# Gated product kept in PSUM, row maxima in two groups of 32 rows, another opening of the first cross attention, and other orders of steps

### What is the reference?

```python
def cross_attention_0(x, ctx):            # D=256, 16 heads of 64, LayerNorm of x first
    q, k, v = norm(x) @ w_q, ctx @ w_k, ctx @ w_v
    return x + softmax(q k^T / 8) v @ w_out + b_out

def feed_forward_2(x):                    # 6 times over, 16 heads of 64, windows of 64 tokens
    x = local_attention(rotary(l2norm(q)), rotary(l2norm(k)), v) @ Wo + x
    a, gate = split(layernorm(x) @ W1 + b1)         # 682 each
    x = (a * gelu(gate)) @ W2 + b2 + x
```

### What does the change do?

The gated product is written over the product of the up projection in PSUM, where the two instructions that split it read it; before, it was written to SBUF. `up` and `exact.0` now wait for the split (`g_ready`) and not for the product (`hidden`).

The maxima of the even heads (a2 = 0) go to rows 0 to 3 and those of the odd heads to rows 32 to 35; a `shift` matmul takes 4 rows, where it took 128.

In the first cross attention the load of `w_q` is issued ahead of the second chunk of x; its split is cut in two halves which come before the scaling of x, the keys go to two banks of their own, fifteen warm-up matmuls come ahead of them and two (were ten) ahead of the queries, and GpSimd's split of `w_out` waits until x is split.

All four order lists of the transformer are replaced: the same steps, other places.

```diff
-WARM = {... "l0x": (10, 4, 3, 6, 4, 5), ...}
+WARM = {... "l0x": (2, 4, 3, 6, 4, 5, 15), ...}
...
-    KF = max(1, NC * KEYS // BANK)
+    KF = 2 if SPLIT else 1
+    KEY_BANKS = (4, 1) if SPLIT else (2,)
...
-        lead = [("mean", 0)]
-        for n in range(KF):
-            lead.append(("key", 0, n))
-        lead.append(("var", 0))
-        lead += [("val_in", 0), ("scale", 0)]
-        lead.append(("warm", 0, FREE_BANK, W_XN))
+        if SPLIT:
+            pe_lead = [("mean", 0), ("warm", 0, FREE_BANK, WARM[name][6]), ("key", 0, 0), ("var", 0), ("key", 0, 1), ("val_in", 0)]
+            dve_lead = [("mean", 0), ("query_weights", 0, 0), ("scale", 0), ("query_weights", 0, 1), ("split", 0), ("key", 0, 0), ("key", 0, 1)]
+            act_lead = [("mean", 0), ("query_weights", 0, 0), ("query_weights", 0, 1), ("var", 0), ("split", 0), ("val_in", 0)]
...
+                    pool.wait_ge(xn_split.sem, xn_split.at(0, 1))
                     pool.wait_ge(loaded.sem, W.n_loads)
...
     PE_ORDERS = {
         "even": (
-            "exact.0 shift.0 rough.3 exact.1 shift.1 values.0 maxturn.1 exact.2 shift.2 values.1 exact.3 outturn.0 shift.3 values.2 "
+            "exact.0 shift.0 rough.3 exact.1 values.0 shift.1 exact.2 maxturn.1 values.1 shift.2 exact.3 shift.3 outturn.0 values.2 "
...
-        mtok = s.sb("max_by_token", [P, 2, NT, 8])
+        HR = 32 + NQ
+        mtok = s.sb("max_by_token", [P, 2, NT, HR])
...
-                        head = 2 * (QP * q + i) + a2
-                        ins = pe.matmul(ps[:, EXACT_BANKS[q % 2][a2], i * T + first:(i + 1) * T], minus[:, head % 8, :], mT[:, head // 8, first:T],
-                                        start=False, stop=i == QP - 1)
+                        heads = slice(32 * a2, 32 * a2 + NQ)
+                        ins = pe.matmul(ps[:, EXACT_BANKS[q % 2][a2], i * T + first:(i + 1) * T], minus[heads, QP * (q % 2) + i, :],
+                                        mT[heads, q // 2, first:T], start=False, stop=i == QP - 1)
...
-                    pe.wait_ge(hidden.sem, hidden.at(it, f - 1))
+                    pe.wait_ge(g_ready.sem, g_ready.at(it, f - 1))
...
-                side, product = T if f < NF - 1 else 0, gate[0:rows, f % 2, new:T]
-                dve.scalar_tensor_tensor(out=product, in0=ps[0:rows, f % 2, side + new:side + T], scalar=b1[0:rows, 0, f:f + 1],
-                                         in1=product, op0=ALU.add, op1=ALU.mult).then_inc(hidden.sem, 1)
+                side = T if f < NF - 1 else 0
+                product = ps[0:rows, f % 2, side + new:side + T]
+                dve.scalar_tensor_tensor(out=product, in0=product, scalar=b1[0:rows, 0, f:f + 1], in1=gate[0:rows, f % 2, new:T],
+                                         op0=ALU.add, op1=ALU.mult).then_inc(hidden.sem, 1)
                 dve.wait_ge(hidden.sem, hidden.at(it, f + 1))
                 high(g[0:rows, f % 2, new:T], product).then_inc(g_high.sem, 1)
```

More of the change, by code:

```diff
@@ L25 @@
 BANK = 512
-WARM = {"start": 10, "l0f": (4, 6, 7), "l1f": (5, 12, 4, 8, 12, 6, 4), "l3f": (5, 6, 8), "l0x": (10, 4, 3, 6, 4, 5), "l1x": (3, 2, 2, 3, 3, 3), "l2f": (10, 6, 13), "l2x": (3, 2, 2, 3, 3, 3), "l3x": (3, 2, 2, 3, 3, 3)}
+WARM = {"start": 10, "l0f": (4, 6, 7), "l1f": (5, 12, 4, 8, 12, 6, 4), "l3f": (5, 6, 8), "l0x": (2, 4, 3, 6, 4, 5, 15), "l1x": (3, 2, 2, 3, 3, 3), "l2f": (10, 6, 13), "l2x": (3, 2, 2, 3, 3, 3), "l3x": (3, 2, 2, 3, 3, 3)}
 def upper(x):
@@ L184, in load_keys, with load_queries @@
             sp.dma_start(self.wk[0:rows, k, :], self.w["wk"][k * P:k * P + rows, :]).then_inc(self.wk_loaded.sem, 16)
+    def load_queries(self, sp):
+        sp.dma_start(self.wq[:, :, :], self.w["wq"].rearrange("(k p) n -> p k n", p=P)).then_inc(self.wq_loaded.sem, 16)
     def load_others(self, sp):
         w = self.w
-        sp.dma_start(self.wq[:, :, :], w["wq"].rearrange("(k p) n -> p k n", p=P)).then_inc(self.wq_loaded.sem, 16)
         for k, rows in CK:
@@ L204, in load @@
         self.load_keys(sp)
+        self.load_queries(sp)
         self.load_others(sp)
@@ L436, in cross_attention @@
     HF = 4 if ffn else 0
-    W_XN, W_CHUNK, W_SHIFT, W_XN_NEXT, W_TURN, W_OUT = WARM[name]
+    W_XN, W_CHUNK, W_SHIFT, W_XN_NEXT, W_TURN, W_OUT = WARM[name][:6]
     FREE_BANK, QUERY_BANK, TAIL_BANK = 0, 2, 4
+    KEY_BANKS = (4, 1) if SPLIT else (2,)
     ST_BANKS = (6, 7, 4, 5)
@@ L464, in cross_attention @@
             oT_low = s.sb("outT_low", [P, NC, T], BF16)
-        wq_high_ready, wq_split, wo_high_ready, wo_split = s.sig("wq_high_ready"), s.sig("wq_split"), s.sig("wo_high_ready"), s.sig("wo_split")
+        wq_high_ready, wq_split, wo_high_ready, wo_split = s.sig("wq_high_ready", KD), s.sig("wq_split", KD), s.sig("wo_high_ready"), s.sig("wo_split")
         xn_high_ready, xn_split, ot_high = s.sig("xn_high_ready"), s.sig("xn_split"), s.sig("outT_high_ready", NC)
@@ L530, in tail @@
             return order + [("update", b)]
-        lead = [("mean", 0)]
-        for n in range(KF):
-            lead.append(("key", 0, n))
-        lead.append(("var", 0))
-        lead += [("val_in", 0), ("scale", 0)]
-        lead.append(("warm", 0, FREE_BANK, W_XN))
+        if SPLIT:
+            pe_lead = [("mean", 0), ("warm", 0, FREE_BANK, WARM[name][6]), ("key", 0, 0), ("var", 0), ("key", 0, 1), ("val_in", 0)]
+            dve_lead = [("mean", 0), ("query_weights", 0, 0), ("scale", 0), ("query_weights", 0, 1), ("split", 0), ("key", 0, 0), ("key", 0, 1)]
+            act_lead = [("mean", 0), ("query_weights", 0, 0), ("query_weights", 0, 1), ("var", 0), ("split", 0), ("val_in", 0)]
+        else:
+            pe_lead = dve_lead = act_lead = [("mean", 0), ("key", 0, 0), ("var", 0), ("val_in", 0), ("scale", 0)]
+        lead = [("warm", 0, FREE_BANK, W_XN)]
         lead += [("query", 0, c) for c in range(NC)] + [("mean", 1)] * (B > 1)
@@ L542, in cross_attention @@
             lead.append(("chunk", 0, n))
-        lead += [("var", 1)] * (B > 1) + [("exact", 0, 0), ("maxturn", 0)] + [("scale", 1)] * (B > 1)
+        lead += [("var", 1)] * (B > 1) + [("exact", 0, 0), ("maxturn", 0)] + [("scale", 1), ("split", 1)] * (B > 1)
         order = lead
@@ L581, in key @@
                     pe.wait_ge(wk_loaded.sem, 32)
-                if n >= 2:
-                    pe.wait_ge(k_taken.sem, n - 1)
                 for i in range(KC):
@@ L587, in key @@
                     for k, rows in CK:
-                        ins = pe.matmul(ps[:, 2 + n % 2, i * KEYS:(i + 1) * KEYS], wk[0:rows, k, c * P:(c + 1) * P],
+                        ins = pe.matmul(ps[:, KEY_BANKS[n], i * KEYS:(i + 1) * KEYS], wk[0:rows, k, c * P:(c + 1) * P],
                                         ctx2[0:rows, k, 0, :], start=k == 0, stop=k == 1)
@@ L606, in query @@
                         pe.wait_ge(wq_loaded.sem, 16)
-                        pe.wait_ge(k_taken.sem, KF)
                         if SPLIT:
-                            pe.wait_ge(wq_split.sem, 1)
+                            pe.wait_ge(wq_split.sem, KD)
+                        else:
+                            pe.wait_ge(k_taken.sem, KF)
                     if SPLIT:
@@ L725, in down @@
                     ins.then_inc(y_ready.sem, 1)
-            for what, b, *at in order:
+            for what, b, *at in pe_lead + order:
                 if what == "mean":
@@ L775, in key @@
                     c = n * KC + i
-                    keys = ps[:, 2 + n % 2, i * KEYS:(i + 1) * KEYS]
+                    keys = ps[:, KEY_BANKS[n], i * KEYS:(i + 1) * KEYS]
                     for j in range(nh):
@@ L823, in update @@
                 ins.then_inc(x_done.sem, 1)
-            for what, b, *at in order:
+            for what, b, *at in dve_lead + order:
                 if what == "mean":
@@ L829, in _ @@
                     ln.dve_scale(dve, b)
[L830 to L835, removed]
+                elif what == "query_weights":
+                    k = at[0]
+                    dve.wait_ge(wq_high_ready.sem, k + 1)
+                    dve.tensor_tensor(wq_low[:, k, :], wq_raw[:, k, :], wq_high[:, k, :], ALU.subtract).then_inc(wq_split.sem, 1)
+                elif what == "split" and SPLIT:
+                    dve.wait_ge(xn_high_ready.sem, xn_high_ready.at(b, 1))
+                    dve.tensor_tensor(xn_low[:, :, :], ln.xn[:, :, :], xn_high[:, :, :], ALU.subtract).then_inc(xn_split.sem, 1)
                 elif what == "turn" and SPLIT:
@@ L879, in exponential @@
                 act.activation(prob[:, j % 4, :], ps[:, ST_BANKS[j % 4], 0:T], ACT.Exp, scale=scale).then_inc(p_ready.sem, 1)
-            for what, b, *at in order:
+            for what, b, *at in act_lead + order:
                 if what == "mean":
@@ L887, in _ @@
                     ln.act_rstd(act, b)
-                elif what == "scale" and SPLIT:
+                elif what == "query_weights":
+                    k = at[0]
+                    act.wait_ge(wq_loaded.sem, 16)
```

(99 more changed lines are left out.)

### What does the profiler show before the change?

The page is one execution under the profiler, slowest core; times in us unless marked ns, Lnnn a source line. Parts: engine busy times, 40 slices in busy tenths (PEclk is TensorE's granted clock), DMA queues, the critical chain, the costliest instruction groups (busy, mean ns, idle before and its releaser), DMA issues. The chain is left out here.

```text
span 1123.8 us, 22666 instructions; the slowest of 8 cores (1111.4 to 1123.8 us)
## 1 busy us (share of the span) xinstructions
PE 1006.6 (90%) x9137; PEld 700.5 (62%) x9137; DVE 639.8 (57%) x1408; ACT 485.1 (43%) x1025; POOL 431.0 (38%) x402
## 2 busy tenths in 40 slices
PE   7698879787999979997999979998998899889887
PEld 4476656343765657674767657674857486657555
DVE  3544673557346665758575665748574746563632
ACT  1232222211236546646455645546554645463222
POOL 1800130204616544618272645628271916280000
PEclk6899879998989989999999989999999969999889
DMA  8202400003112232222322222222222222233000
GB/s 208 65 1 88 124 1 1 1 1 105 29 37 54 63 88 77 67 62 65 96 66 46 71 88 77 66 60 75 89 85 58 74 91 85 64 88 87 1 1 10
DMA packets 57443, 70.65 MB, mean 63 GB/s; under 512 B 19136, under 2 KB 39548, under 8 KB 57084
## 3 DMA queue, kind: packets, MB, share of 16 engines
q1 hardware_dynamic: 57340, 69.21, 22.7%
HBM read 58.28 MB, written 0.26 MB: 52 GB/s over the span
## 5 line engine op out<-in xcount | busy, mean ns | idle before, releaser
L41 PE MATMUL l2f_ps<-l2f_in_wqkv,l2f_xs 128*128 128x512 f32 x272 | 154.1, 566 | 1.2 <-DVE l2f_sin_part L2266 0.4
L2441 POOL TENSOR_TENSOR l2f_by_token<-l2f_by_token,l2f_sin_part 128x512 f32<-128x512 f32 x90 | 114.7, 1279 | 34.0 <-DVE l2f_sin_part L2266 33.9
L2454 POOL TENSOR_TENSOR l2f_w_low<-l2f_in_weight_slots,l2f_w 128x512 bf16<-128x512 f32 (+4 forms) x84 | 66.4, 803 | 157.7 <-ACT l2f_w L2545 157.3
L2454 POOL TENSOR_TENSOR l2f_in_wqkv_low<-l2f_in_weight_slots,l2f_in_wqkv 128x512 bf16<-128x512 f32 x60 | 75.8, 1281 | 129.8 <-ACT l2f_in_wqkv L2545 129.5
L42 PE MATMUL l2f_ps<-l2f_in_wqkv_low,l2f_xs 128*128 128x512 bf16 x272 | 106.3, 391 | 0.0
L43 PE MATMUL l2f_ps<-l2f_in_wqkv,l2f_xs_low 128*128 128x512 bf16 x272 | 105.7, 389 | 0.0
L42 PE MATMUL l2f_ps<-l2f_lows,l2f_w 128*128 128x256 bf16 (+10 forms) x374 | 105.5, 282 | 0.0
L2449 POOL TENSOR_TENSOR l2f_by_token<-l2f_by_token,l2f_rnorm 128x512 f32<-128x512 f32 x90 | 93.0, 1046 | 8.2 <-ACT l2f_rnorm L2503 7.2
L2262 DVE TENSOR_TENSOR l2f_by_token<-l2f_ps,l2f_in_rotary 128x512 f32<-128x512 f32 x90 | 61.7, 686 | 43.9 <-ACT l2f_qk_squares L2487 40.2
L41 PE MATMUL l2f_ps<-l2f_xn_high,l2f_w 128*128 128x256 f32 (+7 forms) x242 | 85.6, 369 | 0.2 <-DVE l2f_lows L2328 0.2
L2115 PE MATMUL l2f_ps<-l2f_qT,l2f_wo 128*128 128x256 f32 (+1 forms) x384 | 84.9, 368 | 0.2 <-ACT l2f_qT L2540 0.2
(11 more groups left out here) (482 smaller groups left out, 2405.4 us busy)
## 6 DMA issues: line engine op xcount, KB each, us to landing
l2f_in_weight_slots<-in_L_ffn_Wqkv SPq DMA_DIRECT2D x72, 256.0 KB, 3.3
l2f_v_by_window<-l2f_v_by_window SPq DMA_DIRECT2D x40, 260.0 KB, 3.2
l2f_in_weight_slots<-in_L_ffn_W SPq DMA_DIRECT2D x36, 256.0 KB, 3.0
l2f_wo<-in_L_ffn_Wo SPq DMA_DIRECT2D x6, 1024.0 KB, 6.2
l2f_in_rotary<-in_rotary SPq DMA_DIRECT2D x6, 512.0 KB, 5.4
l0f_in_w<-in_L_ffn_W SPq DMA_DIRECT2D x2, 1024.0 KB, 11.1
l1f_in_weights<-in_L_ffn_w SPq DMA_DIRECT2D x2, 1024.0 KB, 8.8
l0x_in_wq<-in_L_xattn_w_q SPq DMA_DIRECT2D x1, 1024.0 KB, 11.3
```

Source lines behind the costliest of these rows:

```text
L41: pe.matmul(out, weights[0].bitcast(F32R), moving[0].bitcast(F32R), start=start, stop=False)
L2441: pool.tensor_tensor(part, part, tsn[:, n % 2, :], ALU.add).then_inc(rope_ready.sem, 1)
L2454: pool.tensor_tensor(low, raw, w, ALU.subtract).then_inc(done.sem, 1)
```

### What were the times without the change?

| what | value |
|---|---|
| median of 3 runs | 1127.44 us (1125.25 to 1131.02) |
| the profiled execution's own time | 1125.98 us |
| its span | 1123.8 us |
| TensorE busy, whole span | 1006.6 us (90%) |
| VectorE, ScalarE, GpSimd busy | 639.8, 485.1, 431.0 us |
| transformer, 320 to 1030 us of the span: TensorE busy | 658.33 of 710 us, granted clock 0.96 |
| in it: TensorE's waits for `g_low` ahead of `down` | 29.7 us in 10 waits, the longest 5.8 us |
| opening, 20 to 40 us: TensorE busy, granted clock | 12.07 of 20 us, 0.76 |

### What was expected?

TensorE was taken as the transformer's bound, busy for 658 of 710 us. From 1127.4 us, 6 (opening), 11 (gated product) and 8 (shift matmuls) came off, orders 0, giving 1102 us, range 1091 to 1115 us.

### Did it help?

Faster: a run takes 4.8% less time than it did.

The changed kernel takes 1073.49 us (median of 9 runs) against 1126.33 us (median of 10 runs): ratio 0.9524, 95% interval 0.9504 to 0.9545, or about 54 us less. The forecast was 1102 us, some 25 us less. The medians are of all runs, the ratios of those outside a slower state that any kernel falls into now and then.

A forecast was written before the change was run, and what follows sets the result against it.

The forecast's parts named there:

- Gated product in PSUM: Transformer, rounding copy: 0.3 to 0.6 us less for each block; about 11 of 29.7 us of waits ahead of `down` go.
- the later wait of `up`: Transformer: costs nothing, as `down.f` stands ahead of `up.f+2` and waits for the same split.
- The matmuls that subtract the maxima (`shift`), on two groups of 32 rows: Transformer: two groups of 32 rows can overlap but weight loads stay; 8 us off about 28 us for 192 matmuls.
- New orders of steps: Transformer order lists: work unchanged, counted as 0, with 8 us either way put into the range.
- Opening of the first cross attention: Split of `w_q` half moved ahead of scaling x: 6 us off, not the whole 8.0 us wait; weights must land.
- The strongest way to the other side: Eleven inner passes: new orders bring TensorE waits of about 3 us each, ending at 1135 us; slower by over 0.5%: 0.03.

### Why was the prediction right in direction and too small?

**The main cause.** The kernel is 54 us faster (ratio 0.9524), and some 45 of them come from one thing: in the kernel before, in five of the twelve passes of the transformer, one VectorE instruction, the rounding copy of the gated product from SBUF to SBUF, took 3.1 to 5.55 us instead of 0.2 to 0.3, until GpSimd had a gap between its own instructions; TensorE waited for it, up to 5.8 us, and then ran at half clock for some four microseconds. With the product in PSUM no such copy is over 0.43 us. This part alone, in the kernel before, gave 46 us (1079.36 against 1124.64 us, ratio 0.9592); shortening GpSimd's instructions instead (64 of 512 columns, the rest left out), with the product left in SBUF, gave a ratio of 0.9567 and copies of at most 298 ns.

The Trainium skill, "SBUF — State Buffer", section "Who interferes with whom", states that a VectorE instruction with two SBUF inputs, or a `tensor_scalar` in a two-port mode, contends with GpSimd for a shared pair of ports, and one with at most one SBUF input outside those modes doesn't. The trace agrees: both SBUF forms were held, 5.55 and 5.68 us; with the product in PSUM none was. The page also says that whichever of the two issues first gets the pair "for the whole instruction" and the other is blocked. Holds of 0.93 us fit that, one GpSimd instruction being about 1 us long; but the three longest copies waited for five in a row, the one running and the four behind it.

**Gated product in PSUM: 11 us forecast, about 45 measured.** This is the step that failed. The prediction rightly named the rounding copy between SBUF and SBUF, held up by another engine, as the cost, and the wait ahead of `down` as what it costs. But it took the mean duration (684 ns for 256 columns, 925 for 66) for the duration of each copy and so put 0.3 to 0.6 us on every block. The least, median and longest were 187, 294 and 5551 ns, and the waits behind the five longest copies were 25.3 of the 31.3 us. A mean that is larger for the smaller shape was the sign of it: 3.7 us for four copies were one of 3.1 and three of 0.2. So was the table: 29.7 us in 10 waits are 3 us each, which 0.3 to 0.6 us a block can't make. In the event nearly all of the waits went, 28.8 us (31.3 to 2.5), and not 11. The other part was left out of the sum: after a wait of 5.8 us the granted clock was 0.50 for 4 us and the matmul took 0.55 us, not 0.36. With this part alone TensorE's busy time fell by 17.8 us at an unchanged number of matmuls.

The prediction also said that the later wait of `up` (for the split and not for the product) costs nothing. That held as far as the trace shows it: the waits for that split came to 3.2 us in all after the change.

**The matmuls that subtract the maxima (`shift`), on two groups of 32 rows: 8 us forecast, 3 to 5 measured.** The busy time of the 192 matmuls fell by 10 us (28.0 to 18.0). Alone, though, the part gave about 4 us (ratio 0.9967, interval 0.9947 to 0.9987), and on top of the gated product in PSUM the transformer became 2.7 us shorter (684.7 to 682.0 us, medians of 8 cores). The saving in the busy time of these matmuls was nearly right (8 for 10 us); that all of it reaches the end was the error: TensorE's whole busy time in the transformer fell by 5 us with this part alone. The Trainium skill, "TensorE: Matmul & The Clock Gate", section "Why this matters for your kernels", says that matmuls on distinct groups of 32 rows run concurrently; the trace agrees, with 100 ns of busy time each, where it was 156, and a single one as long as before (273 ns).

**New orders of steps: 0 us forecast, 8 either way.** Right on top of the gated product in PSUM, wrong for the orders alone. Alone they gave 16 us (ratio 0.9855); with the product in PSUM, putting the old orders back cost 1 to 3 us (ratio 0.9548 against 0.9524, overlapping). Both took away the same waits: the orders alone brought them from 31.3 to 18.0 us.

**Opening of the first cross attention: 6 us forecast, 4 or less seen.** The transformer starts at 318.3 us, where it started at 322.0 (medians of 8 cores). In the experiments whose opening was unchanged this start lies between 318.5 and 321.0 us, and in the one other kernel with the new opening it is 316.8 us, so the gain is some 2.5 us by the means and hardly above the spread. It was not run alone. The two traces suggest where the rest went. The first query's result is taken at 30.3 us, where it was 41.8, 11.5 us earlier. But GpSimd's splits, which had held the first chunk, now meet the second. VectorE's rows for the scaling and the split of x, first those of before, in the order of time:

```profile
25.99 3.40 DVE L148 TENSOR_TENSOR l0x_squares<-l0x_centered,l0x_rstd 128x512 f32<-128x512 f32 x1
29.31 6.60 DVE L833 TENSOR_TENSOR l0x_wq_low<-l0x_in_wq,l0x_wq_high 128x2048 bf16<-128x2048 f32 x1
35.83 4.08 DVE L835 TENSOR_TENSOR l0x_xn_low<-l0x_squares,l0x_xn_high 128x512 bf16<-128x512 f32 x1
```

and then those of after, with the second chunk's in the last two rows:

```profile
17.76 0.69 DVE L148 TENSOR_TENSOR l0x_squares<-l0x_centered,l0x_rstd 128x512 f32<-128x512 f32 x1 [0.53 <-ACT l0x_rstd L158]
18.37 1.22 DVE L838 TENSOR_TENSOR l0x_wq_low<-l0x_in_wq,l0x_wq_high 128x1024 bf16<-128x1024 f32 x1
19.50 0.68 DVE L841 TENSOR_TENSOR l0x_xn_low<-l0x_squares,l0x_xn_high 128x512 bf16<-128x512 f32 x1
...
40.90 2.84 DVE L148 TENSOR_TENSOR l0x_squares<-l0x_centered,l0x_rstd 128x512 f32<-128x512 f32 x1
44.43 4.21 DVE L841 TENSOR_TENSOR l0x_xn_low<-l0x_squares,l0x_xn_high 128x512 bf16<-128x512 f32 x1 [0.70 <-ACT l0x_xn_high L900]
```

The split of `w_q`, which the prediction took to cost 6.6 us, takes 2.4 us in two halves when GpSimd is idle. The split of 512 columns takes 0.68 us free and 4.21 us held; it ends at 48.6 us, half a microsecond after GpSimd's instruction (43.27 + 4.83 = 48.1). TensorE waits 5.6 us for it, and its clock is then 0.50 in the next six microseconds:

```profile
48.00:54.00 6.00, 5.21 (x20) 4.01 (x21) 0.64 (x1) 1.02 (x3) 0.09 (x1) 0.50 0.00 0
54.00:60.00 6.00, 6.00 (x49) 5.34 (x49) 2.24 (x8) 2.46 (x8) 0.00 (x0) 1.00 0.01 3
```

Forecasting 6 and not 8 us "since the weights still have to land" named another limit than the traces show: there the second chunk's split gives part of the gain back. No run separates the two.

**The strongest way to the other side**, new orders that bring new waits of 3 us to each pass, did not come: with the orders alone the waits ahead of `down` fell from 31.3 to 18.0 us.

### What carries over to other kernels?

Read the least, median and longest duration of an instruction before costing it by its mean; where a smaller shape has the larger mean, look for the few that stand still, and see what the other engines do at that moment. A VectorE copy, or an instruction with two inputs in SBUF, that TensorE waits for should not lie beside an unbroken run of GpSimd instructions: let it read one from PSUM, or shorten the run. Count what follows a long wait of TensorE too: here some 18 us of added busy time, at the lower clock, came with 29 us of waits.
